# Rows sorted by expert as they are written: ranks in the loop, a scattered store and preset weights

### What does this kernel compute?

```python
h = h + attn(layernorm(h))                      # (8, 384, 192)
x = layernorm(h).reshape(-1, 192)               # 3072 tokens
probs = softmax(x @ router_w)                   # 8 experts
p, e_idx = max(probs, -1), argmax(probs, -1)
# for every token t with expert e = e_idx[t]:
out[t] = h[t] + p[t] * (relu(x[t] @ wi[e]) @ wo[e])   # 192 -> 768 -> 192
```

### Which lines change?

The row store becomes a buffer of 8 regions, one for each expert, each with room for every token and one block more. Ranks are counted in the loop for two batches at a time (then one and one for the last two), each group carrying the counts of the group before. The slot of a row is its expert's region plus its rank, and POOL scatters each tile of rows by an indirect DMA. Slots past an expert's last token hold a fill row whose token number is out of bounds; it is written at the first 256 rows of each region in the prologue, and the last block of an expert reads its last 256 rows where it has more than 256. A block is then one plain read by SyncE. Each row carries its token number and its unscaled logits with the shift. Expert 0 always gets at least one block, so that its weights are loaded and split in the loop and after it, into both buffers; the second is loaded anew where block 1 has another expert.

```diff
-RANK_BATCH = B - 2
-TG = TILES // 2
+RX = TILES * P + BLK
+GROUPS = ((0, 2), (2, 4), (4, 6), (6, 7), (7, 8))
-    rows = nc.dram_tensor("rows", (TOKENS, RW), F32, kind="Internal").ap()
+    rows = nc.dram_tensor("rows", (E * RX, RW), F32, kind="Internal").ap()
...
-            for b in range(B):
-                sp.wait_ge(*((s_lg, b + 1) if b + 1 < B else (s_done, 1)))
-                sp.dma_start(rows[b * NT * P:(b + 1) * NT * P, :].rearrange("(t p) d -> p t d", p=P),
-                             row[b % 2][:, :, :]).then_inc(s_rows[b % 2], 16)
+            def load_rows(r, at):
+                sp.dma_start(hs[r][:, :, :], rows[bass.ds(at, BLK), :].rearrange("(s p) d -> p s d", p=P))\
+                  .then_inc(s_hs[r], 16)
+
+            sp.wait_ge(s_red, 3)
+            load_up(0, 0)
+            load_down(0, 0)
+            for e in range(E):
+                sp.dma_start(rows[e * RX:e * RX + BLK, :].rearrange("(s p) d -> p s d", p=P), ap(fill[:, :], 0, [[0, ST], [1, RW]]))\
+                  .then_inc(s_fill, 16)
+            sp.wait_ge(s_kg, B)
+            load_up(0, 1, s_pre)
+            load_down(0, 1, s_pre)
...
             sp.wait_ge(s_plan, 1)
-            block(0, 0, True)
+            at = [row_at(b) for b in range(2)]
+            sp.wait_ge(s_fill, 16 * E)
+            sp.wait_ge(s_rows, 16 * TILES)
+            load_rows(0, at[0])
+            load_rows(1, at[1])
...
+            sp.wait_ge(s_pl, 3)
+            with sp.If(is_fresh(sp, 1)):
+                load_up(e, 1)
+                load_down(e, 1)
...
-            def lane_rows(k, tiles):
-                pool.wait_ge(s_lo, k + 1)
-                for n in tiles:
-                    g.tensor_scalar(oh_lo[:, n, :], iota_lane[:, :], lo_f[:, n:n + 1], None, ALU.is_equal)\
-                     .then_inc(s_ohlo, 1)
...
+            def scatter_rows(b):
+
+                g_ = LASTS.get(b + 1, LASTS.get(b + 2))
+                pool.wait_ge(s_slot, g_ + 1)
+                pool.wait_ge(s_rs, g_ + 1)
+                pool.sem_inc(s_issue, 1)
+                for n in range(b * NT, (b + 1) * NT):
+                    g.indirect_dma_start(out=rows,
+                                         out_offset=bass.IndirectOffsetOnAxis(
+                                             ap=slots[:, n:n + 1].bitcast(U32), axis=0),
+                                         in_=row[:, n, :], in_offset=None, bounds_check=E * RX - 1,
+                                         oob_is_err=False).then_inc(s_rows, 16)
...
             for b in range(B):
-                if b >= 2:
-                    scaled_logits(b - 2)
                 low_queries(b)
-                if b + 4 < B:
-                    repeated_features(b + 4)
-            scaled_logits(B - 2)
-            lane_rows(0, range(TG))
-            lane_rows(1, range(TG, POOL_TILES))
+                if b >= 3:
+                    scatter_rows(b - 3)
+            for b in range(B - 3, B):
+                scatter_rows(b)
...
+                if b in (1, 2, 3):
+                    act.wait_ge(s_raw[0], 64)
+                    a.activation(wh[0][:, PART[b - 1]], raw[0][:, PART[b - 1]], ACT.Copy).then_inc(s_wh, 1)
             h2(B - 1)
             deviation(B - 1)
+            act.wait_ge(s_pre, 64)
+            for c in PART:
+                a.activation(wh[1][:, c], raw[1][:, c], ACT.Copy).then_inc(s_ph, 1)
...
+                ch.link(d.tensor_tensor(cnt[:, :], cnt_j[:, :], least[:, :], ALU.max))
...
-            pe.wait_ge(s_ohhi, 1)
-            pe.wait_ge(s_ohlo, POOL_TILES)
-            pe.wait_ge(s_ohlo_v, TILES - POOL_TILES)
-            for n in range(TILES):
-                last = mm(Q0[:, 0:2 * NTILE], oh_lo[:, n, :], oh_hi[:, n, :, :].rearrange("p k s -> p (k s)"),
-                          n == 0, n == TILES - 1)
-            last.then_inc(s_inv, 1)
```

More of the change, by code:

```diff
@@ L37 @@
 NBLK = 20
-CUM0, CNT0 = NT * P, NT * P + TG * E
+RX = TILES * P + BLK
+GROUPS = ((0, 2), (2, 4), (4, 6), (6, 7), (7, 8))
+LASTS = {last: g for g, (_, last) in enumerate(GROUPS)}
+CUM0 = 412
+CNT0 = CUM0 + NT * E
+RUN0 = [sum((n1 - n0) * NT + 1 for n0, n1 in GROUPS[:g]) for g in range(len(GROUPS) + 1)]
 LAST_MIN = (TILES * P // BLK - 1) // 2
@@ L245, in fusion_kernel @@
         zt = sb("zt", [G2, 2, NT * P])
-        row = [sb(f"row{i}", [P, NT, RW]) for i in range(2)]
-        dl = sb("dl", [P, NT, E])
+        row = sb("row", [P, TILES, RW])
         st6 = sb("st6", [P, NT, 6])
[L249 to L268, removed]
@@ L280, in fusion_kernel @@
[L280 to L283, removed]
+        mv = sb("mv", [P, TILES, 2])
+        std = sb("std", [P, TILES])
+        mx = sb("mx", [P, 2 * NT])
+        ge = sb("ge", [P, 2 * NT, E])
+        ohf = sb("ohf", [P, 2 * NT, E])
+        key = sb("key", [P, 2 * NT])
+        runs = sb("runs", [P, RUN0[-1] + 1, E], BF16)
+        slots = sb("slots", [P, TILES], I32)
@@ new lines, in fusion_kernel @@
+        cnt = sb("cnt", [1, E])
+        cnt_i = sb("cnt_i", [1, E], I32)
+        cnt_j = sb("cnt_j", [1, E], I32)
+        last_row = sb("last_row", [1, E])
+        first_block = sb("first_block", [1, E])
+        blk_end = sb("blk_end", [1, E])
+        step_b = sb("step_b", [1, E])
+        ones_e = sb("ones_e", [1, E])
+        at_or_after = sb("at_or_after", [1, NBLK, E])
+        starts = [sb(f"starts{i}", [1, NBLK, E]) for i in range(2)]
+        startf = [sb(f"startf{i}", [1, NBLK]) for i in range(2)]
@@ L391, in fusion_kernel @@
         s_done = sem("s_done")
[L392 to L397, removed]
+        s_cum = sem("s_cum")
+        s_slot = sem("s_slot")
+        s_rows = sem("s_rows")
+        s_fill = sem("s_fill")
+        s_pre = sem("s_pre")
+        s_ph = sem("s_ph")
+        s_pl = sem("s_pl")
         s_plan = sem("s_plan")
-        s_sid = sem("s_sid")
-        s_tab = sem("s_tab")
         s_raw = [sem(f"s_raw{i}") for i in range(2)]
@@ L405, in fusion_kernel @@
         s_wd = sem("s_wd")
-        s_gidx = sem("s_gidx")
         s_issue = sem("s_issue")
         s_sidx = sem("s_sidx")
-        s_hs = [[sem(f"s_hs{i}_{k}") for k in range(ST)] for i in range(2)]
+        s_hs = [sem(f"s_hs{i}") for i in range(2)]
         s_res = sem("s_res")
@@ L462, in fusion_kernel @@
         WB = ((0, NF), (NF, NF - 1), (2 * NF - 1, NF))
-        RK = (H1, Q0)
+        PART = (slice(0, FF), slice(FF, 2 * FF), slice(2 * FF, W_COLS))
         TB = {1: H0, 2: H1}
         PP, UU, YY = bank[0], bank[1:4], bank[4:8]
+        PAIR_END = {last + 1: g for g, (first, last) in enumerate(GROUPS) if last - first == 2}
         @block_.sync
@@ L493, in block, with row_at @@
-            def block(j, r, first=False):
+                  .then_inc(done or s_raw[r], 16)
+            def row_at(b):
+                return sp.value_load(row_base[0:1, bass.ds(b, 1)], min_val=0, max_val=E * RX - BLK)
+            def load_rows(r, at):
[7 more added lines that the diff above has]
+                  .then_inc(s_fill, 16)
@@ L495, in block @@
+            sp.wait_ge(s_kg, B)
+            load_up(0, 1, s_pre)
+            load_down(0, 1, s_pre)
+            def block(j, r):
                 b = 2 * j + r
                 e = sp.value_load(blk_expert[0:1, bass.ds(b, 1)], min_val=0, max_val=E - 1)
[L497 to L500, removed]
+                at = row_at(b)
                 sp.wait_ge(s_wl, 2 * b - 2)
@@ L504, in block @@
                     load_up(e, r)
-                    sp.wait_ge(s_wd, b - 1)
+                with sp.Else():
+                    sp.sem_inc(s_raw[r], 48)
+                sp.wait_ge(s_xn, 2 * b - 2)
+                sp.wait_ge(s_xa, 2 * b - 2)
+                sp.wait_ge(s_exp, 2 * b - 2)
+                sp.sem_inc(s_load, 1)
+                sp.wait_ge(s_res, b - 1)
+                sp.wait_ge(s_sidx, b - 1)
+                sp.sem_inc(s_load, 1)
+                load_rows(r, at)
+                sp.wait_ge(s_wd, b - 1)
+                sp.sem_inc(s_load, 1)
+                with sp.If(is_fresh(sp, b)):
                     load_down(e, r)
                 with sp.Else():
-                    sp.wait_ge(s_wd, b - 1)
-                    sp.sem_inc(s_raw[r], 64)
+                    sp.sem_inc(s_raw[r], 16)
             sp.wait_ge(s_plan, 1)
-            block(0, 0, True)
-            end = sp.value_load(last_pair[0:1, 0:1], min_val=0, max_val=NBLK // 2 - 1 - LAST_MIN) + LAST_MIN
-            for s_ in range(ST):
-                sp.wait_ge(s_hs[0][s_], 16)
-            block(0, 1, True)
+            at = [row_at(b) for b in range(2)]
[3 more added lines that the diff above has]
+            load_rows(1, at[1])
+            e = sp.value_load(blk_expert[0:1, 1:2], min_val=0, max_val=E - 1)
+            end = sp.value_load(last_pair[0:1, 0:1], min_val=0, max_val=NBLK // 2 - 1 - LAST_MIN) + LAST_MIN
+            sp.wait_ge(s_pl, 3)
+            with sp.If(is_fresh(sp, 1)):
+                load_up(e, 1)
+                load_down(e, 1)
+            with sp.Else():
```

(164 more changed lines are left out.)

249 lines of the change are left out of this document (100 added, 149 removed).

### Where does the old version spend its time?

How to read it: one execution, slowest core, us unless ns; L and a number is a source line. 1 busy time by engine, 2 the same in 40 slices (tenths; PEclk the granted TensorE clock), 3 DMA queues, 4 the chain that set the end, 5 groups by cost and what they waited for, 6 DMA issues and landing times.

```text
span 279.0 us, 5454 instructions
## 1 busy us (share of the span) xinstructions
PE 198.7 (71%) x1377; PEld 182.7 (65%) x1377; DVE 190.4 (68%) x589; ACT 128.4 (46%) x351; POOL 162.5 (58%) x266
## 2 busy tenths in 40 slices
PE   0267208899998876202075999979999999999950
PEld 0232106799997755102074999969999999999940
DVE  6889983668888874683625688665877676667840
ACT  2023622465554444211327576563755555555620
POOL 7789960333332134874840889756876666665830
PEclk9999999999999997555558899986999999999995
DMA  4200000001111110116198713870111111192200
GB/s 92 35 9 1 1 0 1 0 2 44 47 44 47 46 44 0 44 50 194 31 206 247 203 40 93 247 203 14 41 58 58 58 58 51 50 227 72 35 21 1
DMA packets 15699, 18.94 MB, mean 68 GB/s; under 512 B 2913, under 2 KB 12786, under 8 KB 15680
## 3 DMA queue, kind: packets, MB, share of 16 engines
q1 hardware_dynamic: 12384, 12.88, 15.9%
q0 software_dynamic: 3296, 5.85, 9.0%
HBM read 13.87 MB, written 5.43 MB: 69 GB/s over the span
## 4 chain that ended last, share of the span: by engine, by line
PE 47%; DVE 17%; issue 9%; DMA 8%; POOL 7%; ACT 6%; ACTq 1%; SPq 1%; POOLq 1%; DVEq 0%
PE bank L1558 42%; DMA hs<-rows,gr 4%; DMA raw<-wo_dram 3%; POOL oh_lo L701 3%; PE bank L1653 2%; ACT whl L958 2%; POOL prm L544 2%; PE bank L1731 1%; DMA prm<-qparams_dram,ids 1%; DVE hl L1497 1%; PE bank L1601 1%; POOL hs L747 1%; DVE tmp L1027 1%; DVE whl L1492 1%; ACT zx L892 1%
## 5 line engine op out<-in xcount | busy, mean ns | idle before, releaser
L1558 PE MATMUL bank<-whl,hh 128*128 128x384 f32 x180 | 59.6, 393 | 4.1 <-DVE hl L1497 4.1
L1558 PE MATMUL bank<-xh,whl 128*128 128x256 f32 x360 | 57.6, 286 | 1.6 <-DVE xh L1486 1.6
L1558 PEld LDWEIGHTS bank<-xh,whl 128*128 128x128 f32 x360 | 51.4, 194 | 2.0 <-DVE xh L1486 2.0
L1497 DVE SCALAR_TENSOR_TENSOR hl<-bank,hh 128x512 fp32r<-128x512 f32 x45 | 31.1, 691 | 25.3 <-ACT hh L963 24.8
L963 ACT ACTIVATE hh<-bank 128x512 fp32r<-128x512 f32 x45 | 26.7, 593 | 44.4 <-PE bank L1558 44.4
L1558 PE MATMUL bank<-whl,hl 128*128 128x192 f32 x180 | 46.8, 260 | 0.0
L762 POOL DMA_INDIRECT out_dram<-sa,sr x30 | 30.1, 1005 | 25.5 <-DVE sa L1541 19.5
L747 POOL DMA_INDIRECT hs<-rows,gr x32 | 34.6, 1081 | 9.9 <-issue 8.9
L1558 PEld LDWEIGHTS bank<-whl,hh 128*128 128x128 f32 x180 | 36.0, 200 | 6.7 <-DVE hl L1497 5.9
L695 POOL TENSOR_TENSOR hl<-zt,hh 96x384 fp32r<-96x384 f32 x16 | 15.7, 999 | 36.1 <-ACT hh L899 36.1
L1558 PEld LDWEIGHTS bank<-whl,hl 128*128 128x128 f32 x180 | 36.6, 204 | 0.0
(11 more groups left out here) (319 smaller groups left out, 455.5 us busy)
## 6 DMA issues: line engine op xcount, KB each, us to landing
raw<-wo_dram SPq DMA_DIRECT2D x7, 576.0 KB, 6.2
raw<-wi_dram SPq DMA_DIRECT2D x7, 384.0 KB, 4.2
raw<-wi_dram SPq DMA_DIRECT2D x14, 192.0 KB, 5.1
rows<-row SPq DMA_DIRECT2D x8, 303.0 KB, 3.1
hs<-rows,gr POOLq DMA_INDIRECT x32, 3.3
out_dram<-sa,sr POOLq DMA_INDIRECT x30, 2.4
wq_in<-qkv_wT_dram SPq DMA_DIRECT2D x1, 432.0 KB, 4.2
pw<-proj_w_dram SPq DMA_DIRECT2D x1, 144.0 KB, 4.2
```

The costliest lines, as they stand in the source:

```text
L1497: d.scalar_tensor_tensor(hl[r][:, 2 * c:2 * c + 2, :], UU[c][:, :].rearrange("p (c t) -> p c t", c=2), 0.0, hh[r][:, 2 * c:2 * c + 2, :].b ...
L1558: return t_.matmul(o, l, r_, start=start, stop=stop)
```

### How long did it take before?

| | before |
|---|---|
| time, median of 3 runs (range) | 284.02 us (283.17 to 286.11) |
| the profiled execution: time, span | 280.7 us, 279.0 us |
| busy over the span: PE, DVE, ACT, POOL | 198.7, 190.4, 128.4, 162.5 us |
| from 100 to 130 us: PE, DVE, POOL busy, granted clock | 10.46, 18.44, 18.09 us, 0.63 |
| from 130 to 140 us: PE, DVE, POOL busy, granted clock | 0.98, 5.55, 7.34 us, 0.50 |
| from 140 to 150 us: PE, DVE, POOL busy, granted clock | 7.46, 2.75, 3.02 us, 0.74 |

### What did the forecast say?

Between attention and the experts only routing was taken to bound the kernel, and TensorE the block loop. 284 us less 10.5 (routing) less 2 (block 1's weights) plus 3 (attention) gave about 275 us, range 269 to 284 us.

### What happened to the run time?

New time over old: 0.9345, so faster.

The changed kernel takes 260.72 us (median, 259.34 to 264.89) against 283.6 us for the kernel before, run beside it: a ratio of 0.9345, 95% interval 0.9277 to 0.9413.

The account below looks back on a forecast made before the run.

Parts of the forecast that it names:

- a gain of 2 us in the block loop: Block loop: block 1's weights, whose late landing ended a TensorE wait, are asked for earlier or already there; perhaps 2 us.
- The block loop stays bound by TensorE: Block loop: TensorE was busy 40.00 of 40 us, so taking the gathers from POOL brings little there.
- The term for attention: Attention: added small matmuls, vector operations and three weight copies on ScalarE cost 3 us.
- The routing term: Between attention and first block: scatters and a plain read replace one-hot tables, matmuls and gathers; rows come 10.5 us earlier.
- The slow case: Expert 0 without tokens adds a block of about 7.5 us, scatters twice as long add 12 us: about 294 us.

### Why was the prediction wrong?

The forecast was a gain of 10.5 us between attention and the first block (routing), a gain of 2 us in the block loop, and a loss of 3 us in attention, about 275 us in all; 260.72 us was measured. The direction was right. Three terms were not.

**The step that failed most: "The block loop stays bound by TensorE: it was busy 40.00 of 40 us, so POOL's lost gathers bring little there".** The figure is true of 200 to 240 us, a stretch in which no weights are loaded, and was read as true of the whole loop. Over the loop TensorE idled 16.8 of 137.1 us before. The loop gave 9.0 us, the largest part of the gain, where the sum held 2, for block 1's weights. The cause is late requests: block 1's weights were asked for only when the first gathered rows had landed, which cost TensorE 2.28 us in block 0, the first of the 15, and POOL issued the gather of block 5's rows behind a weight split and a scatter, which cost 1.69 us in block 4. After each wait the granted clock was at its lower level (0.50 and 0.51) for 3 and 6 us, so these blocks took 14.05 and 12.53 us instead of 9.94 and 8.00. That late requests are the cause was shown on the old kernel: with the weights asked for early and the gathers ahead of the scatters, and nothing else, its block loop took 128.4 us against 128.1 in the changed kernel. Half of the reason in the forecast stands: once the requests are made in time, taking the gathers from POOL is worth 0.3 us of the loop at most.

Not all of the 8.6 us in the two blocks is a fixed price of the waits. With only the weights asked for early, TensorE waited as long in block 4 as before (2.0 to 2.1 us in all), but the clock stayed at 1.00 and the block took 10.14 us instead of 12.53; with only the gathers ahead, block 0 waited as long (3.0 to 3.1 us) and took 12.67 instead of 14.05. So 3.8 of the 8.6 us hang on a low clock that followed the waits in one execution and not in another; what decides it stays open.

**The term for attention, which "gains small matmuls, vector operations and three weight copies" and was put at a loss of 3 us, had the wrong sign.** The change was charged with what it adds, and nothing was credited for the old count of ranks that it takes out. That count of 12 tiles lay on the loop's own chain: three batches took 8.2, 8.2 and 7.9 us where the two ahead of them took 7.1. With it moved behind the loop in the old kernel, the same three took 7.1, 6.9 and 6.6 us, at a granted clock of 1.00 in both. The changed kernel counts in the loop too, for fewer tiles at a time, and its steps are 7.1, 7.0 and 6.7 us; why its count costs so little was not tested apart. From batch 4 on it is 4.2 us sooner at the last hidden rows than the old kernel (30.3 against 34.5 us), of which 2.7 are left in the two profiles, as batch 4 itself started 1.5 us later, behind a granted clock of 0.79 from 50 to 58 us (1.00 in the old kernel). The three weight copies on ScalarE cost nothing that can be seen: the steps of the three batches that hold them are 7.00, 7.77 and 7.20 us with them, and 7.00, 7.79 and 7.13 in the changed kernel without preset weights.

**The routing term, 10.5 us, was right in its mechanism and off in size: it gave 8.6.** The one-hot tables, the 24 matmuls and the gathers went, and 12 scatters on POOL took their place, as forecast. But they were priced by the busy time of one, 1.0 us; each comes with 0.30 us of issue, and the last two took 1.4 to 1.5 us while VectorE split weights (in the kernel without preset weights, where it did not, none took over 1.0). So the 12 ran from 106.2 to 122.2 us, 16 us and not 12. They started 3.5 us sooner than forecast, because the attention loop was faster. The read of the rows took 2.6 us, forecast 3. That the first rows came at 126.7 us, close to the 127.5 forecast, is thus luck: two errors that cancel. The weights of expert 0, loaded and split ahead, are part of this term, which the forecast did not see: with no weights loaded before it is settled which rows and weights each block reads, the stretch from the last hidden rows to the first matmul took 23.6 us instead of 19.9, and the kernel 263.24 us. The second copy loaded ahead, for block 1, was not used with these inputs. The rest of the 8.6 us is read from the two profiles; no run takes it apart.

**The slow case that the forecast allowed for did not come.** A new block for an expert without tokens would have cost 7.5 us; the 15 blocks stayed 15, and the scatters were not twice as slow.

The main cause of the measured outcome is thus not one but three: requests made in time in the block loop (9.0 us), a shorter way from the last hidden rows to the first block (8.6 us, 3.7 of them by the preset weights), and an attention loop without the old rank count on its chain (2.7 us in the two profiles, more with the clock alike). They make up the 20.3 us between the profiled executions. The 2.6 us by which the medians differ more are not explained by these profiles.

### What carries over to other kernels?

Before a loop is called bound by an engine, take that engine's idle time over the whole loop and not over its best stretch, and look for what follows each wait: here two waits of 4 us together stood in blocks that took 8.6 us more, since the clock went down behind them, as it did in some executions and not in others. Price an operation that is taken away from the loop's chain as carefully as one that is added. And where an engine's queue both serves the next step and finishes the last, put the request that is needed first in front: that alone, two small edits, gave the old kernel's block loop all but 0.3 us of what the large change gave it.

### What did the runs show of the hardware?

A VectorE operation can be held until a POOL instruction ends. In the changed kernel without preset weights, the normalisation of 128x128 elements took 2.68 us when it began 0.01 us after a POOL split of 128x1152, and ended 0.09 us after it; elsewhere the same instruction took 0.34 us. In the kernel before it took 2.49 us, from 0.21 us after the start of such a split to 0.09 us after its end. The Trainium skill, on the page "SBUF — State Buffer", section "Who interferes with whom", says that when VectorE runs in one of its two-port modes, it and GpSimd contend for a shared pair of ports: whichever issues first has the pair for its whole instruction, and the other fully blocks. The trace agrees: both times POOL began first and VectorE ended 0.09 us after it. In which mode VectorE ran is not shown here.

The clock does not fall behind every wait of such a size. In the kernel before, 1.1 us after a wait of 1.69 us in block 4, it was granted at 0.51 for 6 us; behind one of 1.28 us at the same place, with block 1's weights asked for early, it stayed at 1.00, and so it did behind waits of 1.43 and 1.71 us in block 0, with the gathers ahead of the scatters.

A plain read of 204 KB issued 0.7 us behind a weight load of 576 KB landed in 4.0 to 5.4 us, about with the load (4.9 us, median of its kind in that run); without a load ahead of it, it took 2.5. With the rows asked for first, the reads took 2.4 to 4.0 us and the down weights 7.9 (median). Scatters of rows to DRAM that ran beside weight loads landed in 4.8 to 5.9 us, against 2.4 to 3.1 without them.
